# Row sums merged in pairs on VectorE, and x normalised in a transposed layout

## What was changed

In the attention, the sums of two groups of four steps are added by VectorE (`merge`, 128x2048, in the place of the second), so that a group of heads needs 6 tiles with ones instead of 10; the last chunk of the last group keeps the finer scheme. The planner knows the merge, and four of its constants are changed. A place of the probabilities is now given back when the product, the add and the merge that read it are done, not only after the product with ones.

In the projection, the input is also given in a second layout, with the width on the partitions. The statistics are still taken from the rows; mean and 1/deviation go to DRAM and come back spread over all partitions, GpSimd subtracts the mean and VectorE multiplies, and TensorE's transposes of x are gone. In the feed-forward, the constants have a semaphore each, in the place of one for all four.

```diff
-            def load(n, u):
+            def load_x(n, u):
                 if not before(n, 2):
-                    wait_alone(sp, tp_ok, n - 1, waited)
+                    wait_alone(sp, agg_ok, n - 1, waited)
                 sp.dma_start(x_t[:, u, :], x[bass.ds(n * P, P), :]).then_inc(x_in[u], 16)
 
-            load(0, 0)
-            for k in range(KT):
+            def load_xt(n, u):
+                if not before(n, 2):
+                    wait_alone(sp, xl_ok, n - 1, waited)
+                sp.dma_start(xt[:, u].rearrange("p k t -> p (k t)"), x_cols[bass.ds(n * P, P), :]
+                             ).then_inc(xt_in[u], 16)
+
+            def spread_stat(n, u):
...
+                wait_alone(sp, rstd_ok, n + 1, waited)
+                row = stat_s[bass.ds(n, 1), :]
+                sp.dma_start(row.rearrange("o (p s) -> (o p) s", s=2), stat[:, u, :]).then_inc(stat_out[u], 16)
+                if not before(n, 2):
+                    wait_alone(sp, xn_ok, n - 1, waited)
+                wait_alone(sp, stat_out[u], 8 * (n - u) + 16, waited)
+                sp.dma_start(stat_rows[:, u].rearrange("p t s -> p (t s)"),
+                             row.rearrange("o c -> (o c)").partition_broadcast(P)).then_inc(stat_in[u], 16)
+
+            def load_weights(k):
                 if k >= STAGED:
                     sp.wait_ge(w_lo_ok, k - STAGED + 1)
                 sp.dma_start(w_nat[:, k % STAGED, :], wqkv[k * P:(k + 1) * P, :]).then_inc(w_in[k], 16)
-                if k == 2:
-                    load(1, 1)
+
+            load_x(0, 0)
...
+            load_weights(0)
+            load_xt(0, 0)
+            for k in range(1, 4):
+                load_weights(k)
+            spread_stat(0, 0)
...
+            def less_mean(n, u):
+                pool.wait_ge(xt_in[u], 8 * (n - u) + 16)
+                pool.wait_ge(stat_in[u], 8 * (n - u) + 16)
+                pool.tensor_tensor(xt[:, u], xt[:, u],
+                                   stat_rows[:, u, :, 0].unsqueeze(1).broadcast_to([P, KT, P]),
+                                   ALU.subtract).then_inc(xc_ok, 1)
...
-            def turn_x(n, u):
-                pe.wait_ge(xn_ok, n + 1)
-                if not before(n, 1):
-                    pe.wait_ge(xh_ok, n)
-                    pe.wait_ge(xl_ok, n)
-                for k in range(KT):
-                    mm = pe.transpose(tp[:, k * P:(k + 1) * P], x_t[:, u, k * P:(k + 1) * P], ident[:])
-                mm.then_inc(tp_ok, 1)
...
+            def by_rstd(n, u):
+                dve.wait_ge(xc_ok, n + 1)
+                dve.tensor_tensor(xt[:, u], xt[:, u],
+                                  stat_rows[:, u, :, 1].unsqueeze(1).broadcast_to([P, KT, P]),
+                                  ALU.mult).then_inc(xn_ok, 1)
...
+JOINED = {0: [[0]], 1: [[0, 1]], 2: [[0, 1], [2]], 3: [[0, 1], [2, 3]]}
+LAG = PER + 2
...
+        for quads in JOINED[c]:
+            bases = [STEPS.index((c, PER * q)) for q in quads]
+            for t in bases:
+                for k in range(1, PER):
+                    added[t + k] = t
+            for one, two in zip(bases, bases[1:]):
+                merged[two] = one
+            summed.setdefault(min(NS - 1, bases[-1] + LAG + (c == CH - 1) + 2 * (len(bases) > 1)), []).append(bases[-1])
+    return added, merged, summed
...
-        taken = [self.weighed(t)]
-        if ("sum", t) in self.events:
-            taken.append(self.summed(t))
-        if t in self.added:
-            taken.append(self.summed(self.added[t]))
-        return max(taken)
+        return self.summed(t) if ("sum", t) in self.events else self.weighed(t)
...
+             "merge": (2160, 2240)}
+    ENOUGH = 4
     FIRST = {"max": -1000, "logits": 0}
-    RESERVE = {"max": 1000, "logits": 1600}
-    HUNGER = {"max": 1200, "logits": 1400}
+    RESERVE = {"max": 800, "logits": 1400}
+    HUNGER = {"max": 350, "logits": 1800}
...
+            def merge(g, t):
+
+                sums = sums_of(g)
+                one, two = probs[:, place(g, sums.merged[t])], probs[:, place(g, t)]
+                dve.wait_ge(add_ok, NA * g + sums.adds.index(sums.last_add(t)) + 1)
+                if sums.merged[t] in sums.merged:
+                    dve.wait_ge(merge_ok, NM * g + sums.merges.index(sums.merged[t]) + 1)
+                dve.tensor_tensor(two, two, one, ALU.add).then_inc(merge_ok, 1)
...
-            sp.dma_start(ident[:], ident_d).then_inc(consts_in, 16)
-            sp.dma_start(iota[:], iota_d).then_inc(consts_in, 16)
-            sp.dma_start(bias_t[:], bias.partition_broadcast(P)).then_inc(consts_in, 16)
+            sp.dma_start(ident[:], ident_d).then_inc(ident_in, 16)
+            sp.dma_start(bias_t[:], bias.partition_broadcast(P)).then_inc(bias_in, 16)
             load_x(0, 0)
+            sp.dma_start(iota[:], iota_d).then_inc(iota_in, 16)
             load_xt(1, 1)
-            sp.dma_start(b_f[:], lora_b).then_inc(consts_in, 16)
+            sp.dma_start(b_f[:], lora_b).then_inc(b_in, 16)
...
-            pe.wait_ge(consts_in, 64)
+            pe.wait_ge(ident_in, 16)
...
+    tiles = given["L0_attn_hidden_states"].reshape(TILES, P, KT, P)
     return {
         "L0_attn_hidden_states": given["L0_attn_hidden_states"],
+        "x_cols": tiles.transpose(0, 3, 2, 1).reshape(TOKENS, HID),
```

More of the change, by code:

```diff
@@ L96, in three_passes, with project_qkv @@
     return pe.matmul(out, sta_lo, mov_hi, start=False, stop=last)
-def project_qkv(nc, x, wqkv, wb, rope, ident_d, early, wb_in, q_s, k_s, v_s, xt_s):
+def project_qkv(nc, x, x_cols, wqkv, wb, rope, ident_d, early, wb_in, q_s, k_s, v_s, xt_s, stat_s):
     with ExitStack() as ctx:
@@ L109, in project_qkv @@
         bn = s.sb("bn", [P, 2, HID // BANK, 6], F32)
-        mean_var = s.sb("mean_var", [P, 2, 2], F32)
+        xt = s.sb("xt", [P, 2, KT, P], F32)
+        stat = s.sb("stat", [P, 2, 2], F32)
+        stat_rows = s.sb("stat_rows", [P, 2, P, 2], F32)
         var_eps = s.sb("var_eps", [P, 2], F32)
-        rstd = s.sb("rstd", [P, 2], F32)
         minus_half = s.sb("minus_half", [P, 1], F32)
@@ L136, in project_qkv @@
         rstd_ok = s.sem("rstd_ok")
+        xt_in = [s.sem("xt_in0"), s.sem("xt_in1")]
+        stat_out = [s.sem("stat_out0"), s.sem("stat_out1")]
+        stat_in = [s.sem("stat_in0"), s.sem("stat_in1")]
+        xc_ok = s.sem("xc_ok")
         xn_ok = s.sem("xn_ok")
-        tp_ok = s.sem("tp_ok")
         xh_ok = s.sem("xh_ok")
@@ L173, in _, with store_xt @@
                 sp.dma_start(w_nat[:, k % STAGED, :], wqkv[k * P:(k + 1) * P, :]).then_inc(w_in[k], 16)
-                if k == 2:
-                    load(1, 1)
-            sp.dma_start(rope_t[:], rope).then_inc(rope_in, 16)
-            sp.wait_ge(w_lo_ok, KT)
-            for k in range(KT):
-                sp.dma_start(early[:, k, :], wb[k * P:(k + 1) * P, :]).then_inc(wb_in[k], 16)
+            load_x(0, 0)
[4 more added lines that the diff above has]
+            spread_stat(0, 0)
+            load_x(1, 1)
+            load_xt(1, 1)
+            for k in range(4, STAGED):
+                load_weights(k)
+            load_x(2, 0)
+            spread_stat(1, 1)
+            for k in range(STAGED, KT):
+                load_weights(k)
+            sp.dma_start(rope_t[:], rope).then_inc(rope_in, 16)
+            def store_xt(n, u):
+                for half, t, ready in ((0, xt_hi, xh_ok), (1, xt_lo, xl_ok)):
+                    wait_alone(sp, ready, n + 1, waited)
+                    sp.dma_start(xt_s[half, bass.ds(n * P, P), :], t[:, u].rearrange("p k c -> p (k c)").bitcast(F32)
+                                 ).then_inc(xt_out[u], 16)
             def store(n, u):
                 toks = bass.ds(n * P, P)
[L183 to L186, removed]
                 wait_alone(sp, v_ok, n + 1, waited)
@@ L194, in store, with tile @@
                                  f[:, HID // P:FT, :].bitcast(F32)).then_inc(f_out, 16)
[L196 to L200, removed]
+            store_xt(0, 0)
+            def tile(n, u):
+                known = isinstance(n, int)
+                if not known or n + 3 < TILES:
+                    load_x(n + 3, 1 - u)
+                if not known or n + 2 < TILES:
+                    load_xt(n + 2, u)
+                    spread_stat(n + 2, u)
+                if known and n == 1:
+                    sp.wait_ge(w_lo_ok, KT)
+                    for k in range(KT):
+                        sp.dma_start(early[:, k, :], wb[k * P:(k + 1) * P, :]).then_inc(wb_in[k], 16)
+                if not before(n, 1):
+                    store(n - 1, 1 - u)
+                if not known or n + 1 < TILES:
+                    store_xt(n + 1, 1 - u)
+            by_pairs(sp, TILES - 2, tile)
+            tile(TILES - 2, 0)
+            tile(TILES - 1, 1)
+            store(TILES - 1, 1)
             sp.wait_ge(f_out, 64 * TILES)
@@ L213, in rstd_of @@
                 wait_alone(pool, agg_ok, n + 1, waited)
```

(148 more changed lines are left out.)

2 lines of the change are left out of this document (removed).

## What the kernel has to compute

```python
xn = (x - mean(x)) / sqrt(var(x) + 1e-5)
q, k, v = xn @ Wq.T, xn @ Wk.T, xn @ Wv.T        # q and k get rotary embedding
attn = softmax(causal(q @ k.T / sqrt(32))) @ v   # 4 query heads share a key head
w = top-2 of softmax(xn @ W_router.T), made to sum to 1
lora = sum over experts of w[e] * (xn @ A[e].T) @ B[e].T * 2
out = x + attn @ Wo.T + xn @ W_base.T + b_base + lora
```

## Baseline

| stretch, us | PE busy | DVE busy | ACT busy | POOL busy | granted PE clock |
|---|---|---|---|---|---|
| 0 to 60 | 46.16 | 34.38 | 17.82 | 9.35 | 1.00 |
| 60 to 1060 | 972.30 | 381.87 | 103.01 | 180.32 | 0.98 |
| 1060 to 1140 | 65.61 | 32.93 | 3.73 | 11.22 | 0.80 |
| 1200 to 2000 | 797.04 | 641.40 | 507.63 | 723.18 | 1.00 |
| 2000 to 3000 | 997.35 | 798.42 | 638.16 | 914.28 | 1.00 |
| 3300 to 3475 | 170.30 | 19.59 | 0.00 | 0.00 | 1.00 |

### Its profile

The page is one execution under the profiler, slowest core; times in us unless marked ns, Lnnn a source line. Parts: engine busy times, 40 slices in busy tenths (PEclk is TensorE's granted clock), DMA queues, the critical chain, the costliest instruction groups (busy, mean ns, idle before and its releaser), DMA issues. The chain is left out here.

```text
span 3474.8 us, 52328 instructions
## 1 busy us (share of the span) xinstructions
PE 3389.0 (98%) x19312; PEld 2384.8 (69%) x19312; DVE 2032.4 (58%) x3963; ACT 1373.2 (40%) x2618; POOL 1954.9 (56%) x611
## 2 busy tenths in 40 slices
PE   8999999699998999999999999999999999979999
PEld 6888888699998555555555555555555555538887
DVE  5444444322323887888787788778788877821111
ACT  2111111100000456666666666666666666650000
POOL 1212212111111489989898998989899998950000
PEclk9999999899998899999999999999999999989999
DMA  7454554444444202220220222022122202026555
GB/s 263 159 169 151 165 159 143 155 148 145 145 145 129 62 23 70 68 56 25 68 68 22 65 68 59 22 68 68 29 60 68 65 16 68 23 84 197 192 193 171
DMA packets 294579, 352.49 MB, mean 101 GB/s; under 512 B 52865, under 2 KB 206977, under 8 KB 294273
## 3 DMA queue, kind: packets, MB, share of 16 engines
q1 hardware_dynamic: 294400, 350.14, 33.1%
HBM read 202.22 MB, written 146.80 MB: 100 GB/s over the span
## 5 line engine op out<-in xcount | busy, mean ns | idle before, releaser
L887 POOL TENSOR_TENSOR p_probs<-p_probs 128x2048 f32<-128x2048 f32 (+3 forms) x474 | 1754.0, 3708 | 227.1 <-PE p_o L1012 174.5
L1069 DVE TENSOR_REDUCE p_mx<-p_sm 128x1 f32<-128x512 f32 (+3 forms) x2240 | 1365.1, 667 | 238.1 <-PE p_sm L971 211.2
L916 ACT ACTIVATE p_probs<-p_st 128x512 f32<-128x512 f32 (+1 forms) x2240 | 1168.4, 589 | 547.6 <-PE p_st L995 327.6
L971 PE MATMUL p_sm<-p_k_st,p_q_st 96*128 96x512 f32 x1536 | 619.8, 428 | 2.0 <-DVE p_mx L1069 1.1
L995 PE MATMUL p_st<-p_q_st,p_k_st 98*128 98x512 f32 x1536 | 587.1, 413 | 7.1 <-ACT p_probs L916 7.0
L1012 PE MATMUL p_o<-p_probs,p_v_st 128*32 128x512 f32 (+3 forms) x5120 | 547.8, 534 | 0.0
L971 PEld LDWEIGHTS p_sm<-p_k_st,p_q_st 96*128 96x128 f32 x1536 | 288.1, 191 | 241.2 <-DVE p_mx L1069 151.3
L995 PEld LDWEIGHTS p_st<-p_q_st,p_k_st 98*128 98x128 f32 x1536 | 287.2, 191 | 132.1 <-ACT p_probs L916 64.7
L222 POOL TENSOR_TENSOR p_rot<-p_by_cos,p_by_sin 128x1280 f32<-128x1280 f32 x32 | 94.7, 2960 | 467.7 <-DVE p_by_sin L374 467.7
L1012 PEld LDWEIGHTS p_o<-p_probs,p_v_st 128*32 128x32 f32 x5120 | 134.1, 109 | 265.6 <-issue 159.5
L94 PE MATMUL p_qkv<-p_w_hi,p_xt_hi 128*128 128x512 f32 x768 | 309.4, 403 | 4.8 <-DVE p_xt_lo L360 2.4
(11 more groups left out here) (94 smaller groups left out, 3751.1 us busy)
## 6 DMA issues: line engine op xcount, KB each, us to landing
p_q_st<-q_halves SPq DMA_DIRECT2D x192, 256.0 KB, 4.7
p_x<-in_L_attn_hidden_states SPq DMA_DIRECT2D x64, 512.0 KB, 4.2
xt_halves<-p_xt_hi SPq DMA_DIRECT2D x32, 512.0 KB, 5.1
xt_halves<-p_xt_lo SPq DMA_DIRECT2D x32, 512.0 KB, 5.7
q_halves<-p_f_hi SPq DMA_DIRECT2D x32, 512.0 KB, 3.3
q_halves<-p_f_lo SPq DMA_DIRECT2D x32, 512.0 KB, 4.1
p_xt_hi<-xt_halves SPq DMA_DIRECT2D x32, 512.0 KB, 3.8
p_xt_lo<-xt_halves SPq DMA_DIRECT2D x32, 512.0 KB, 4.6
```

What stands on the lines that cost most here:

```text
L887: pool.tensor_tensor(total, total, probs[:, place(g, t), :, q0:BANK], ALU.add).then_inc(add_ok, 1)
L916: act.activation(out, src, ACT.Exp, scale=SM_SCALE).then_inc(p_ok, 1)
L971: mm = pe.matmul(sm[:, at, :], queries(h0), k_st[u][0:MROW, x * BANK:(x + 1) * BANK], start=True, stop=True)
L1069: dve.tensor_reduce(out, src, AX.X, ALU.max).then_inc(piece_used, 1)
```

## Timing with the edit

Slower: a run takes 3.5% more time than it did.

The kernel after the change took 3599.05 us, the median of 4 runs (3593.49 to 3603.27), beside 3477.8 us for the kernel before: a ratio of 1.035, 95% interval 1.034 to 1.037. The profiled execution has a span of 3601.5 us, 126.7 us more than before.

The account below looks back on a forecast made before the run. In the attention it took TensorE as never idle, with GpSimd close behind. From 3478.8 us: projection -25 and +9, feed-forward -8, attention +15, giving 3470 us, between 3415 and 3535.

Parts of the forecast that it names:

- the attention 15 us longer: Attention: merge stalls of TensorE, 50 us, outweigh the at most 34 us that GpSimd's free time allows back; put at +15.
- 50 us of stalls: Attention: each merge waits 0 to 4.6 us for a running GpSimd add; about 0.8 us of TensorE stall per merge.
- 34 us of gain: Attention: GpSimd has about 175 us free, merges take 141 us of it, so at most 34 us come back.
- The exclusion itself: Attention: merges with both operands in SBUF do not run beside GpSimd adds; one waits until the other has ended.
- The far case: Attention: merges regularly wait for a whole 4.59 us add, stalling TensorE 2 us each, 124 us; about 3544 us; slower had 0.37.
- the three banks of maxima behind VectorE: Attention: VectorE's maxima queue behind a waiting merge with only three banks; part of the 0.8 us stall per merge.
- The gain of TensorE: Attention: sixty tiles with ones leave TensorE, each worth about 1.0 us, 60 us in all.
- 23 us later where 9 were forecast: Projection: the first tile waits for the statistics' trip through DRAM and two more passes, about 9 us later.
- 37 us came back over 31 tiles where 25 were forecast: Projection: a turn of x holds TensorE 0.79 us; dropping 31 of them gives 25 us.
- In the feed-forward 8 us were forecast: Feed-forward: TensorE no longer waits 21.00 us for lora_b; weights and tile still hold it, so 8 us come back.

## Afterwards

### Why the prediction was wrong

The main cause of the slowdown: the merges have two operands in SBUF, and such an operation on VectorE and an add on GpSimd wait for each other. With every merge made into a reduction of the same length over one operand, same waits and same order, the kernel took 3443.2 us; with the two-operand merges 3599.1 us. These 156 us turn a gain of some 35 us into a loss of 121 us. The forecast was 3470 us, between 3415 and 3535, with the attention 15 us longer: 50 us of stalls less 34 us of gain. It became 149 us longer: 160 us that the exclusion costs less a gain of some 10 us.

- The exclusion itself was forecast, and rightly, from one meeting in the feed-forward: a subtraction of 1.14 us that took 2.34 beside a GpSimd add. The Trainium skill, "SBUF — State Buffer", section "SBUF: two separate sides", says that VectorE and GpSimd have one pair of ports in common, that an operation with two SBUF inputs takes it against a GpSimd operation that reads SBUF, and that the one which comes second is blocked until the first has ended. The traces agree: the 16 merges that began behind a running add took 5.49 to 6.65 us in place of 2.28, and the 46 adds that began while a merge was under way took about 2 us longer. Of the one-operand reductions all 62 took 2.275 to 2.287 us, and the 44 adds that began within one kept their length. The width of the merge is not the reason: with merges cut to eight columns, still of two operands, the two that began behind a running add took 4.57 and 3.38 us and the others about 0.16.

- The step that failed is the size of the stall: about 0.8 us of TensorE for each merge, 50 us in all. The far case, 2 us each, was 124 us and 3544 us in all, which lay outside of the stated range. Measured, the exclusion costs 156 us, 2.5 us for each of the 62 merges. It is not spread as a mean. Between 1200 and 3000 us TensorE stopped 13 times for exponentials, 65.0 us in all or 5.0 us each, once in every group, at the merge that began behind a running add and took 5.51 us in place of 2.28. And 14 times the product with ones waited for a merge, 21.8 us in all; that wait was 0.2 us with the one-operand reductions.

- The way that the estimate named, the three banks of maxima behind VectorE, was a real one, and its price was too low. A second way came with it: the exponentials also waited, up to 4.99 us, for the place of the probabilities that the merge holds, and with both VectorE and ScalarE stopped, TensorE has nothing to issue. But the second adds little. When that place was given back before the merge, with two operands kept, TensorE stopped 15 times for a bank of maxima, up to 4.3 us, and the kernel took 3581.6 us, only 17 us less.

- A term was missing: the clock behind a stall. TensorE stood from 2130.8 to 2135.8 us, and in the 8 us behind that its granted clock was 0.57, products of 0.40 us showing as 0.63. Over the attention TensorE was idle for 127 us, and for 26 us with the one-operand reductions in the same order: 101 us more, 1.6 us for each merge. Its busy time for the same products was 2020 us and 1961 us, 58 us more, at a granted clock of 0.95 and 0.99. Together these make up the 160 us.

- The gain of TensorE was put too high: 60 us for 60 tiles with ones (62 in the traces), or at most 34 us because GpSimd would be full. With merges of only eight columns, which take VectorE 17.5 us in all and lengthen no add of GpSimd, the kernel took 3441.6 us, just 10 us less than the 3451.9 us with the attention of before. Neither the GpSimd time that merges take nor VectorE's own was the limit there. TensorE's weight loads wait 96 us longer for banks of maxima in that trace; whether that is what takes the gain, and which part of the order makes them wait, stays open.

- The early stages were right in sum: -24 us forecast, -22 us in the trace, and 24 us as a kernel with only these stages changed (3451.9 beside 3475.9 us). In the projection that was luck: two errors cancelled. The first product started at 36.55 us, not 13.37, so 23 us later where 9 were forecast; a tile then took 17.58 us, not 18.77, so 37 us came back over 31 tiles where 25 were forecast. The timeline of the start shows why it was late:

```profile
7.53 0.34 SPq L182 DMA_DIRECT2D stat_rows<-p_stat  x1
...
14.91 0.33 SPq L186 DMA_DIRECT2D p_stat_rows<-stat_rows  x1
15.29 0.42 SPq L170 DMA_DIRECT2D p_x<-in_L_attn_hidden_states  x1
...
21.99 1.29 DVE L396 BATCH_NORM_STATS2 p_bn<-p_x 128x6 f32<-128x512 f32 x2 [12.16 <-DMA p_x<-in_L_attn_hidden_states]
...
23.83 1.51 POOL L261 TENSOR_SCALAR p_var_eps<-p_stat 128x1 f32<-128x1 f32 x1 [16.39 <-DVE p_stat L400]
25.42 1.94 POOL L263 TENSOR_TENSOR p_stat<-p_var_eps,p_minus_half 128x1 f32<-128x1 f32 x1
27.32 2.37 POOL L268 TENSOR_TENSOR p_xt<-p_xt,p_stat_rows 128x1024 f32<-128x1024 f32 x1
```

The small store of the statistics (L182) was issued behind four loads of weights, and its return (L186) was issued only 7.4 us later. GpSimd then takes the second tile's statistics ahead of the first tile's subtraction (L268), and the second tile of x was only issued at 15.29 us. Its two tiny operations there took 1.51 and 1.94 us, where their means over the span are 0.26 and 0.61: they fall into the time in which VectorE was splitting weights with two operands (23.55 to 26.93 us), which fits another meeting.

- In the feed-forward 8 us were forecast from splitting the wait for constants; the wait went from 21.00 to 14.29 us, about 7.

### What to carry to other kernels

Before work is moved to VectorE beside a busy GpSimd, look for one meeting of two such operations in the trace: an operation that shows its own length plus the rest of the other's is a sign that they exclude each other. The one that comes second then waits for up to the whole of the other, however short it is itself: here a merge of eight columns took 4.57 us behind an add of 4.57. Do not spread that price as a mean: follow the fixed order to the one meeting for each round where all feeders of TensorE stop at once, and add the time at the lower clock behind the stop. A planner that gives the merge its length when alone (2.16 us here) cannot see these meetings when it makes the order.

### What the runs showed of the hardware that was not expected

The products of the projection came closer together in the kernel in which TensorE no longer transposes x and the split into halves no longer reads it from PSUM: starts 0.233 us apart before (299.88 to 303.38 us, 15 steps) and 0.229 us after (309.95 to 311.78 us, 8 steps), both at a granted clock of 1.00 in their stretch. Over 72 products that is 0.3 us for each tile, and with the 0.79 us that the transposes of x held TensorE in each tile it makes 1.1 of the 1.19 us by which a tile became shorter. Why was not tried.
